# Attention re-associated as (Q Wk) x^T and (P x) Wv^T, kept in SBUF, in a transformer layer on eight cores

## The edit

The kernel is rewritten. q k^T is computed as (Q Wk) x^T: Q from four quarters of the input features, each added to a float32 sum in SBUF by VectorE, then G = Q Wk for the core's own 1024 tokens, then scores of G against x^T. The part of the key bias that is equal for all keys of a query is a column c. P v is computed as (P x) Wv^T. Q, G, P, P x and the context stay in SBUF in regions used again by later stages. P and the normed x1 are transposed by DMA. The output projection, down and both layer norms have tokens on partitions. The feature index is permuted on the host so that a 128-feature chunk of a stage sees one scale row: scales are [128, 128] or [128, 512] tiles, read by all chunks through a broadcast access pattern. int8 weights are loaded as int8. The rank-16 products run four side by side on quarters of TensorE's array.

The core of the diff (almost all of the program changes; setup, and the waits not shown, are left out):

```diff
 def tensor_prog(e):
-    for p in range(NPAN):          # Q, K, V panels of w_qkv
-        ...
-    (transposes, context, w_out, down_lora_in, layer norm sums and broadcasts)
+    for g in range(4):             # Q in four parts of the input features
+        for t in range(8 if g == 0 else 0, 32):
+            ...
+            for c in range(4):
+                mm = e.matmul(pb[t % 8][:, :], s_wq[:, g % 2, m // 4, c, (m % 4) * 128:(m % 4) * 128 + 128],
+                              s_xq[:, 4 * g + c, b * 512:b * 512 + 512], start=(c == 0), stop=(c == 3))
+    for t in range(32):            # G = Q Wk
+        ...
+                mm = e.matmul(pb[t % 8][:, :], s_w[:, (m // 2) % 4, c, (m % 2) * 128:(m % 2) * 128 + 128],
+                              s_q[:, c, b * 512:b * 512 + 512], start=(c == 0), stop=(c == DC - 1))
+    for n in range(NT):            # scores = G x^T, 128 queries
+        ...
+                    mm = e.matmul(pb[k % 8][:, :], s_g[:, c, n * 128:n * 128 + 128],
+                                  s_x[:, c, (kb % 2) * 512:(kb % 2) * 512 + 512],
+                                  start=(c == 0), stop=(c == DC - 1))
+    for b in range(2):             # P x
+        for i in range(4):
+            e.wait_ge(d_pt[4 * b + i], 16)
+        for m in range(DC):
+            ...
+                mm = e.matmul(pb[t % 8][:, :], s_xk[:, c, m * 128:m * 128 + 128],
+                              s_pt[:, c, b * 512:b * 512 + 512], start=(c == 0), stop=(c == DC - 1))
+    for t in range(32):            # (P x) Wv^T
+        ...
+    for t in range(32):            # context x w_out, tokens on partitions
+        ...
+                mm = e.matmul(pb[t % 8][:, :], s_ct[:, c, i * 128:i * 128 + 128],
+                              s_wo[:, c, j * 512:j * 512 + 512], start=(c == 0), stop=(c == DC - 1))
+    for g in range(NGRP):          # 4 groups of 16 units
+        for Q in range(4 * g, 4 * g + 4):
+            for b in range(2):
+                ...
+                    if b == 0:
+                        e.wait_ge(v_wu, u + 1)
+                    for c in range(DC):
+                        mm = e.matmul(pb[bank][:, :], s_wu[:, u % 4, c, :],
+                                      s_x1t[:, c, b * 512:b * 512 + 512], start=(c == 0), stop=False)
+                ...
+                for j in range(4):
+                    e.matmul(pb[4 * (k % 2) + j][:, :], s_bupl[32 * j:32 * j + 32, Q, :],
+                             s_t1[32 * j:32 * j + 32, b * 512:b * 512 + 512],
+                             start=False, stop=True, tile_position=(32 * j, 0)).then_inc(p_up, 1)
+        ...
+        order = last_order() if g == LAST else [(i, db) for db in range(4) for i in range(NT)]
+        for n, (i, db) in enumerate(order):
+            ...
+            for c in range(16):
+                mm = e.matmul(pb[n % 8][:, :], s_x2[:, c, i * 128:i * 128 + 128], s_w[:, db % 2, c, :],
+                              start=(c == 0), stop=(c == 15 and g < LAST))
 def sync_prog(e):
+    for n in range(NT):
+        e.wait_ge(v_nrm, n + 1)
+        e.dma_start_transpose(s_pt[:, :, n * 128:n * 128 + 128], s_p[:, n % 2, :]).then_inc(d_pt[n], 16)
+    ...
+    for i in range(NT):
+        e.wait_ge(v_x1b, i + 1)
+        e.dma_start_transpose(s_x1t[:, :, i * 128:i * 128 + 128], s_x1b[:, i % 2, :]).then_inc(d_x1t[i], 16)
 def vector_prog(e):
+    def deq_up(u):
+        ...
+        if u < 2:
+            e.wait_ge(d_pt[NT - 2 + u], 16)
+        elif u < 4:
+            e.wait_ge(d_x1t[NT - 4 + u], 16)
+        else:
+            e.wait_ge(p_wu, u - 3)
+        e.scalar_tensor_tensor(s_wu[:, u % 4, :, :], s_q8u[:, u % 2, :, :], 7.5,
+                               s_su[:, u % 2:u % 2 + 1, :].to_broadcast([128, DC, 128]),
+                               ALU.subtract, ALU.mult).then_inc(v_wu, 1)
+    deq_up(0)
+    deq_up(1)
+    for i in range(NT):            # residual, layer norm, bf16 copy for the transpose
+        ...
+        if i >= 2:
+            e.wait_ge(d_x1t[i - 2], 16)
+        ...
+        e.tensor_scalar(s_x1b[:, i % 2, :], s_z[:, i, :], s_mv[:, i, 0:1], s_mv[:, i, 3:4],
+                        ALU.subtract, ALU.mult).then_inc(v_x1b, 1)
+    deq_up(2)
+    deq_up(3)
+    (in the last group the closing layer norm of a tile of 128 tokens follows its fourth block of down)
```

More of the change, by code:

```diff
@@ L15 @@
 EPS = 1e-5
[L16 to L32, removed]
-    dram = nc.dram_tensor
[L35 to L56, removed]
-    ARENA = nc.bump_sbuf(LIMIT)[0]
[L58 to L196, removed]
@@ new lines, with build_program, at @@
+D, T, TO, FF, R = 2048, 2048, 1024, 8192, 16
+DC = D // 128
+NT = TO // 128
+RSQH = float(1.0 / np.sqrt(D))
+NGRP = 4
+SCRATCH = 4096
+def build_program():
+    nc = bass.Bass("TRN2", target_bir_lowering=False, dynamic_dma_scratch_size=SCRATCH)
+    dram = nc.dram_tensor
+    xq = dram("xq", [4, 128, 4, TO], F32, kind="ExternalInput")
+    xo = dram("xo", [4, 128, 4, TO], F32, kind="ExternalInput")
+    xk = dram("xk", [8, 128, 2, D], F32, kind="ExternalInput")
+    xr = dram("xr", [NT, 128, D], F32, kind="ExternalInput")
+    wq = dram("wq", [4, 4, 128, 4, 512], F32, kind="ExternalInput")
+    wk = dram("wk", [8, 128, DC, 256], F32, kind="ExternalInput")
+    wv = dram("wv", [8, 128, DC, 256], F32, kind="ExternalInput")
+    wo = dram("wo", [8, 128, 2, D], F32, kind="ExternalInput")
+    bqkv = dram("bqkv", [128, 3 * DC], F32, kind="ExternalInput")
+    bo = dram("bo", [1, D], F32, kind="ExternalInput")
+    upq = dram("upq", [64, 128, DC * 128], I8, kind="ExternalInput")
+    ups = dram("ups", [64, 128, 128], F32, kind="ExternalInput")
+    bup = dram("bup", [128, 64], F32, kind="ExternalInput")
+    aup = dram("aup", [128, DC, 128], F32, kind="ExternalInput")
+    bupl = dram("bupl", [128, 16, 128], F32, kind="ExternalInput")
+    dnq = dram("dnq", [NGRP, 4, 2, 128, 8 * 512], I8, kind="ExternalInput")
+    dns = dram("dns", [4, 128, 512], F32, kind="ExternalInput")
+    bd = dram("bd", [1, D], F32, kind="ExternalInput")
+    adn = dram("adn", [128, 64, 32], F32, kind="ExternalInput")
+    bdnl = dram("bdnl", [128, D], F32, kind="ExternalInput")
+    y = dram("y", [TO, D], F32, kind="ExternalOutput")
+    LIMIT = 224000
+    ARENA = nc.bump_sbuf(LIMIT)[0]
+    SIZES = {F32: 4, BF16: 2, I8: 1}
+    A0, B0, C0, D0, L0 = 0, 65536, 131072, 163840, 196608
+    def at(name, shape, dtype, off):
+        cols = int(np.prod(shape[1:]))
+        assert off % 32 == 0 and off + cols * SIZES[dtype] <= LIMIT, name
+        return nc.alloc_sbuf_tensor_at(name, shape, dtype, offset=ARENA + off)
+    s_xq = at("s_xq", [128, DC, TO], BF16, A0)
+    s_xo = at("s_xo", [128, DC, TO], BF16, A0 + 32768)
+    s_wv = at("s_wv", [128, 8, DC, 256], BF16, A0)
+    s_z = at("s_z", [128, NT, D], F32, A0)
+    s_qacc = at("s_qacc", [128, 32, 512], F32, B0)
+    s_xk = at("s_xk", [128, DC, D], BF16, B0)
+    s_wo = at("s_wo", [128, DC, D], BF16, B0)
+    s_x2 = at("s_x2", [128, 16, TO], BF16, B0)
+    s_wd01 = at("s_wd01", [128, 2, 16, 512], BF16, B0 + 32768)
+    s_q = at("s_q", [128, DC, TO], BF16, C0)
+    s_pt = at("s_pt", [128, DC, TO], BF16, C0)
+    s_ct = at("s_ct", [128, DC, TO], BF16, C0)
+    s_q8d = at("s_q8d", [128, 3, 8, 512], I8, C0)
+    s_aup = at("s_aup", [128, DC, 128], BF16, C0)
+    s_bd = at("s_bd", [128, D], F32, C0 + 4096)
+    s_sd = at("s_sd", [128, 2, 512], F32, C0 + 12288)
+    s_bdnl = at("s_bdnl", [128, D], BF16, C0 + 16384)
+    s_t2a = at("s_t2a", [128, TO], F32, C0 + 20480)
+    s_bupl = at("s_bupl", [128, 16, 128], BF16, C0 + 24576)
+    s_t1 = at("s_t1", [128, TO], BF16, C0 + 28672)
+    s_t2 = at("s_t2", [128, TO], BF16, C0 + 30720)
+    s_wq = at("s_wq", [128, 2, 4, 4, 512], BF16, D0)
+    s_g = at("s_g", [128, DC, TO], BF16, D0)
+    s_px = at("s_px", [128, DC, TO], BF16, D0)
+    s_x1t = at("s_x1t", [128, DC, TO], BF16, D0)
+    s_wd23 = at("s_wd23", [128, 2, 16, 512], BF16, D0)
+    s_wka = at("s_wka", [128, 4, DC, 256], BF16, A0 + 32768)
+    s_wkb = at("s_wkb", [128, 4, DC, 256], BF16, B0)
+    s_p = at("s_p", [128, 2, T], BF16, L0)
+    s_cacc = at("s_cacc", [128, TO], F32, L0 + 8192)
+    s_bo = at("s_bo", [128, D], F32, L0 + 8192)
+    s_x1b = at("s_x1b", [128, 2, D], BF16, L0 + 8192)
+    s_wu = at("s_wu", [128, 4, DC, 128], BF16, L0)
+    s_q8u = at("s_q8u", [128, 2, DC, 128], I8, L0 + 16384)
+    s_su = at("s_su", [128, 2, 128], F32, L0 + 20480)
+    s_adn = at("s_adn", [128, 64, 32], BF16, L0 + 21504)
+    M0 = L0 + 25600
+    s_bqkv = at("s_bqkv", [128, 3 * DC], F32, M0)
+    s_bup = at("s_bup", [128, 64], F32, M0 + 192)
+    s_one = at("s_one", [128, 1], F32, M0 + 448)
+    s_eps = at("s_eps", [128, 1], F32, M0 + 480)
+    s_c = at("s_c", [128, 16], F32, M0 + 512)
+    s_mx = at("s_mx", [128, 2, 4], F32, M0 + 576)
+    s_sm = at("s_sm", [128, 2, 4], F32, M0 + 608)
+    s_m1 = at("s_m1", [128, 2, 8], F32, M0 + 640)
+    s_bn = at("s_bn", [128, NT, 4, 6], F32, M0 + 704)
```

(171 more changed lines are left out.)

1008 lines of the change are left out of this document (381 added, 627 removed).

## The program it belongs to

```python
def attn(x):                     # w_qkv [6144, 2048], w_out [2048, 2048]
    q, k, v = split(x @ w_qkv.T + b_qkv, 3)
    p = softmax(q @ k.T / sqrt(2048))
    return (p @ v) @ w_out.T + b_out

def ffn(x1):                     # q in 0..15; one scale for 64 inputs
    w_up = ((w_up_q - 7.5) * repeat(w_up_scale, 64, axis=1)).T    # [2048, 8192]
    x2 = relu(x1 @ w_up + b_up + x1 @ a_up @ b_upl)
    w_dn = ((w_dn_q - 7.5) * repeat(w_dn_scale, 64, axis=1)).T    # [8192, 2048]
    return x2 @ w_dn + b_dn + x2 @ a_dn @ b_dnl

x = layernorm(x + attn(x))
x = layernorm(x + ffn(x))
```

## The kernel as it stood

| | |
|---|---|
| time, median of 3 runs | 2676.43 us (2652.71 to 2730.27) |
| profiled execution, span of the slowest core | 2653.3 us (cores 2623.9 to 2653.3 us) |
| PE (matmul) busy | 2049.9 us, 77% |
| PEld (weight load) busy | 1008.6 us, 38% |
| DVE busy | 658.3 us, 25% |
| ACT busy | 426.9 us, 16% |
| DMA moved | 246.04 MB, mean 93 GB/s; 597520 of 729853 packets under 512 B |
| chain that ended last | PE 46%, DMA 32%, DVE 7%, issue 6%, ACT 4% |

### One profiled run, no edit

One profiled execution on the slowest core, in us unless ns is written; L12 is line 12 of the kernel. 1 busy time (PEld: TensorE's weight loads), 2 busy tenths in 40 slices (PEclk: granted clock), 3 DMA queues, 4 the chain that ended last, 5 costly groups with the idle time before them and its releaser, 6 DMA issues.

```text
span 2653.3 us, 30490 instructions; the slowest of 8 cores (2623.9 to 2653.3 us)
## 1 busy us (share of the span) xinstructions
PE 2049.9 (77%) x11704; PEld 1008.6 (38%) x11856; DVE 658.3 (25%) x713; ACT 426.9 (16%) x892; POOL 441.2 (17%) x469
## 2 busy tenths in 40 slices
...
GB/s 130 91 102 51 47 32 45 56 41 56 43 63 54 80 119 79 9 82 195 117 97 43 133 121 134 119 131 110 137 123 128 123 125 120 119 127 96 103 17 111
DMA packets 729853, 246.04 MB, mean 93 GB/s; under 512 B 597520, under 2 KB 716352, under 8 KB 729696
## 3 DMA queue, kind: packets, MB, share of 16 engines
...
## 4 chain that ended last, share of the span: by engine, by line
PE 46%; DMA 32%; DVE 7%; issue 6%; ACT 4%; another core or an unknown queue 3%; POOL 2%; DVEq 0%; ACTq 0%; SPq 0%; POOLq 0%
PE pp L477 11%; PE pp L592 11%; DMA v_scr<-s_qev 10%; PE pp L619 9%; DMA s_ds<-sexpd 7%; DMA s_us<-sexpu 5%; PE pp L516 4%; PE pp L539 3%; DMA s_wo<-woutT 3%; PE pp L553 3%; DMA s_vp<-v_scr 2%; DVE s_uq L779 1%; DMA s_dq<-wdnqT 1%; ACT s_qev L662 1%
## 5 line engine op out<-in xcount | busy, mean ns | idle before, releaser
L619 PE MATMUL pp<-s_x,s_dq 128*128 128x512 bf16 x2006 | 464.0, 386 | 86.1 <-DVE s_acc L821 71.5
L592 PE MATMUL pp<-s_xlnb,s_uq 128*128 128x512 bf16 x2005 | 471.1, 386 | 58.7 <-DVE s_acc L337 27.2
L477 PE MATMUL pp<-s_xbf,s_wq 128*128 128x512 bf16 x1506 | 335.2, 382 | 91.0 <-DMA s_wq<-wqkvT 85.2
L619 PEld LDWEIGHTS pp<-s_x,s_dq 128*128 128x128 bf16 x2048 | 197.8, 99 | 352.0 <-issue 139.0
L487 PE MATMUL pp<-s_wq,s_xbf 128*128 128x128 bf16 x4096 | 263.7, 228 | 85.5 <-ACT s_qev L662 85.3
L592 PEld LDWEIGHTS pp<-s_xlnb,s_uq 128*128 128x128 bf16 x2048 | 201.2, 99 | 314.0 <-issue 86.8
L487 PEld LDWEIGHTS pp<-s_wq,s_xbf 128*128 128x128 bf16 x4096 | 249.6, 102 | 99.8 <-issue 93.5
L477 PEld LDWEIGHTS pp<-s_xbf,s_wq 128*128 128x128 bf16 x1536 | 150.9, 98 | 274.7 <-issue 97.5
L727 ACT ACTIVATE s_x<-pp,s_bu 128x512 bf16<-128x512 f32 x128 | 88.0, 687 | 950.7 <-PE pp L607 941.2
L754 DVE TENSOR_REDUCE s_negm<-s_scores 128x1 f32<-128x2048 f32 x8 | 18.3, 2284 | 888.1 <-ACT s_scores L681 888.1
L779 DVE SCALAR_TENSOR_TENSOR s_uq<-s_uq,s_us 128x2048 bf16<-128x2048 bf16 x64 | 145.9, 2289 | 322.6 <-DMA s_us<-sexpu 322.6
...
...
## 6 DMA issues: line engine op xcount, KB each, us to landing
...
s_dq<-wdnqT POOLq DMA_DIRECT2D x128, 256.0 KB, 4.1
s_ds<-sexpd POOLq DMA_DIRECT2D x128, 256.0 KB, 5.3
s_wq<-wqkvT POOLq DMA_DIRECT2D x24, 1024.0 KB, 13.3
s_wo<-woutT POOLq DMA_DIRECT2D x16, 1024.0 KB, 12.2
s_vp<-v_scr SPq DMA_DIRECT2D x16, 1024.0 KB, 7.7
...
```

The lines of the kernel that those rows point to most:

```text
L477: mm = e.matmul(pp[g % 2][:, :], buf[:, dc * PA + oc * 128:dc * PA + oc * 128 + 128], s_xbf[:, dc * T + t * 512:dc * T + t * 512 + 512], s ...
L592: e.matmul(pp[bank][:, :], uq_v[u % 3][:, dc, :], s_xlnb[:, dc * TO + b * 512:dc * TO + b * 512 + 512], start=(dc == 0), stop=False)
L619: mm = e.matmul(pp[k % 4][:, :], dq_v[key % 3][:, i, :], s_x2[:, i * TO + b * 512:i * TO + b * 512 + 512], start=(i == 0), stop=(i == GS - 1))
```

## Expected

TensorE was taken to bound the kernel where it has its data. Its 1615 to 1660 us, plus opening, closing tile, seam after the first norm and other seams, summed to 1685 to 1730 us; forecast 1715 us, between 1650 and 1810.

## Measured

Run time went down by 38.8%.

The changed kernel takes 1631.72 us (median; 1631.31 to 1632.38) against 2672.29 us: a ratio of 0.6124, 95% interval 0.6094 to 0.6153.

The account below looks back on a forecast made before the run.

Parts of the forecast that it names:

- the price of a matmul: Large products on TensorE: 7168 matmuls of 512 columns at 0.221 us each, 1586 us.
- the allowances beside TensorE: Time added to TensorE's work: 15 us opening, 10 us end, 25 us after the first norm, 20 us elsewhere.
- the rank-16 products: Low-rank products: 320 matmuls, 256 on quarters of the array; 28 us if quarters run side by side, 71 us if not.
- 66 us before the first matmul and 85.2 us of waiting for w_qkv: Kernel before: 66 us of input before the first matmul and 85.2 us for wqkv, listed among TensorE's waiting.
- The opening: Start and Q stage: 12 MB at 130 GB/s is 92 us under 113 us of matmul; 15 us allowed.
- The end: Closing norm with tokens on partitions: one tile of 128 tokens left at the end, 10 us.
- The seam after the first norm: After the first norm: wait for the last tile's VectorE work, a DMA transpose and two dequantizations, 25 us.
- Other seams: Remaining seams, besides the one after the first norm: 20 us.
- The rival: Scores and norm: sixteen DMA transposes at 80 us each set the pace, adding about 1050 us, 2760 us; slower given 0.02.
- VectorE's load: Feed-forward: 128 dequantizations of 2.29 us and 128 additions of 0.68 us, 380 us under some 930 us of matmuls.

## Looking back

### Why the prediction was wrong: the direction held, the forecast was 83 us too high

The prediction gave 1715 us, in 1650 to 1810; the kernel took 1631.72 us, 0.6124 of the time before (0.6094 to 0.6153). Its mechanism, a TensorE that is no longer kept waiting and has fewer products, is what the traces show. What failed are the sizes of three terms of its sum: the price of a matmul (36 us too much), the allowances beside TensorE (33 us) and the rank-16 products (some 13 us). Its lower bound left no room for them. One reading was wrong without entering the sum: 66 us before the first matmul and 85.2 us of waiting for w_qkv were named as two waits, but 83.1 of the 85.2 us are the wait before the first matmul, which started at 83.1 us.

**The main cause of the measured outcome.** TensorE is not kept waiting any more: idle 603 us of 2653 before, 37 us of 1630 after. That is 566 us of the 1023 us between the two profiled executions; the other 457 us are busy time, of which 221 us are the saved products. Of the remaining 236 us most lies in small products. Rank-16 products, norm sums and broadcasts, and P's transposes on TensorE were busy for 208 us, added up by groups; the small products that are left come to 41 us. Two of the larger groups before:

```profile
L607 PE MATMUL pp<-s_t,s_bupl 128*128 128x512 bf16 x125 | 47.6, 381 | 4.2 <-DMA s_bdnl<-bdnl 4.1
L276 PE MATMUL pst<-s_h1sq,s_onesb 128*1 128x512 bf16 x64 | 33.8, 528 | 0.0
```

The runs account for the largest pieces. With the saved 1024 matmuls put back the changed kernel took 1852.57 us: 221 us. In the kernel before, leaving out the stores of V to DRAM shortened the V stage from 349 to 231 us: 118 us. Leaving out most scale loads shortened its feed-forward part by 137 us, and keeping all bytes but laying them out in contiguous runs gave 119 of these. Each was measured alone, in one kernel or the other; added up they are 476 us of 1041. That leaves 77 us of the gains of these stages, 64 of them in the feed-forward part, that no run took apart. The other stages (the opening, softmax with its transposes and V's way back, w_out, both norms) are read from the two traces alone: they gave 470 us together (72 + 167 + 22 + 52 + 59 + 97), and no run took them apart, except that waiting for all of x costs the changed kernel 15 to 17 us.

**Price of a matmul: the step that failed first.** The prediction divided 307.35 us of busy time by 1389 weight loads, 0.221 us, in a stretch of the kernel before in which TensorE was busy for 88% of the time. A busy time with interruptions is no price: next to each wait a matmul counts with its whole length (mean 380 ns), not with its place in the stream. The chain of waits of the kernel before has both: 16 matmuls of up right after a wait, and 16 within a stream (start us, us, what).

```profile
1454.84 3.61 PE pp L592 x16
...
1462.34 3.45 PE pp L592 x16
```

3.45 / 16 is 0.216 us, 3.61 / 16 is 0.226 us. In the changed kernel 512 matmuls take 110.5 us, and the 1024 put back cost 0.2157 us each. 7168 of them make 1550 us, not 1586. Where the kernel before waits less, the same division comes nearer: in its Q and K stage TensorE was busy for 335.01 of 342.9 us, with 1538 weight loads, 0.218 us each. The Trainium skill, page "TensorE: Matmul & The Clock Gate", section "Step-by-step: what each phase is for", gives about 216 ns between 512-column matmuls back to back at 2.4 GHz; the measured 0.216 us agrees.

**Rank-16 products.** For 320 of them, 256 on quarters of the array, the prediction left open 28 to 71 us, and the middle of its sum paid 50. Groups of the changed kernel:

```profile
L410 PE MATMUL pb<-s_t,s_bupl 32*128 32x512 bf16 x128 | 12.6, 384 | 0.0
...
L420 PE MATMUL pb<-s_x,s_adn 128*32 128x512 bf16 x128 | 7.6, 380 | 2.7 <-ACT s_x L497 2.7
```

256 matmuls on quarters of the array show 20.2 us of busy time instead of 55 (256 x 0.216): they run side by side. Their place in the stream is read from the chain of waits, as above:

```profile
734.47 0.33 PE pb L410 x4
734.79 13.92 PE pb L391 x64
748.71 0.33 PE pb L410 x4
```

64 full matmuls and four of L410 take 14.25 us, so the four cost 0.43 us, the price of two; 32 of L420 cost 2.05 us, worked out in the same way. Together they cost 22 us, and with the 64 full-size low-rank matmuls at 0.216 us 36 us. That quarters work in parallel is also what the Trainium skill says in "TensorEngine Tiling (Array Packing)", section "Key Properties"; the trace agrees, though four did not come at the price of one. TensorE as a whole was busy for 1593 us, against 1615 to 1660 forecast.

**What stands beside TensorE.** The opening was to cost 15 us and did (15.1 us of waits); the 12 MB of the Q stage at 130 GB/s are 97 us and not 92, if a MB is 1024 KB, still less than its matmuls. The end was to cost 10 us and cost 8.3 us. The seam after the first norm was to cost 25 us, as if TensorE stood through VectorE's work on the last tile, its transpose and the dequantizations. That chain took 19.1 us, but for 10.7 of them TensorE had 48 matmuls, three units of up on the 512 tokens whose x1 had been transposed earlier. Only the fourth unit waited, 8.4 us, because its weights are dequantized into the buffer that the last transpose reads. That transpose took 11.7 us instead of 4.3 us beside three loads issued just ahead of it; at 4.3 us the seam would wait about 1 us (an estimate from these numbers; no run moved the loads). Other seams were to cost 20 us and cost 5.1 us: eight banks and operands loaded ahead carry TensorE over the changes of stage, as the list of waits reads; no run took this apart. Together these are 37 us where 70 were allowed.

**The rival.** The strongest way to no gain was that each of the sixteen transposes takes 80 us and paces its stage. Fourteen of them landed after 4.2 to 4.4 us. One of P took 51.4 us behind 8 MB of loads, so the rival was nearer than the median says. That one was covered by 55 us of other matmuls, and TensorE waited 2.4 us for it.

**The forecast against its own sum.** The sum gave 1685 to 1730 us with both ends built from cautious terms, and the lower bound was set only 35 us below it. Every term that was off was too large: the price came from a kernel that waits, and the allowances had no row behind them. The forecast also lay 7 us above the middle of its own sum, and the sum had no term for matmuls at the lower granted clock after the opening and the seam, some 6 us (32 matmuls took 11.1 us in the opening, and about 10 came 0.43 us apart behind the seam); that these two cancel is luck. VectorE's load was right, 380 us forecast and 375 us by its three groups.
